# Two layers of attention and gating on one core: a third token buffer, and a new order of gate sums, value sums and copies in the first phase

## What was changed

In the first phase the token buffer has three slots instead of two, and the statistics and the inverse root are taken for segment m + 2 instead of m + 1, later in the segment. TensorE does the first gate sums before the third turn and the last value sums, and the second gate sums before the last turn. ScalarE does the third output copy before the fourth exponent, and the fourth output copy before the half-precision copy (`part0`). VectorE does its work in the order that goes with it, both gate results before the last normalisation, and the first of the second layer's value additions before the second statistics. GpSimd does its remainder (`rest`) directly behind its rotation. Outside the first phase, a copy of the second expert bias is dropped and its source read in its place, two event counters of the experts' scales are made one, and the final phase's slots are counted in pairs.

```diff
-        x = sb("x", [P, 2, TT, D])
+        x = sb("x", [P, NX, TT, D])          # NX = 3
@@ loads
-                load(0)
-                load(1)
+                for m in range(NX):
+                    load(m)
...
-                    if m + 2 < NSEG:
-                        load(m + 2)
+                    if m + NX < NSEG:
+                        load(m + NX)
@@ GpSimd
                 inverse_root(st, 0, 0, "var", "rstd", "xn")
+                inverse_root(st, 1, 0, "var", "rstd", "xn")
                 for m in range(NSEG):
                     if m >= 2:
                         rotate(st, m - 2)
-                    if m + 1 < NSEG:
-                        inverse_root(st, m + 1, 0, "var", "rstd", "xn")
-                    if m >= 2:
                         rest(st, m - 2)
                     inverse_root(st, m, 1, "var1", "rstd1", "xn1")
+                    if m + 2 < NSEG:
+                        inverse_root(st, m + 2, 0, "var", "rstd", "xn")
@@ TensorE
                     turn(m, 1)
+                    gate(m, 0)
+                    turn(m, 2)
                     values(m, 3)
-                    turn(m, 2)
-                    gate(m, 0)
+                    gate(m, 1)
                     turn(m, 3)
-                    gate(m, 1)
                     project1(n, 0)
@@ ScalarE
                     for d in range(ND0):
+                        if d == 3:
+                            out_copy(m, 2)
                         ev.wait(act, "shift", m, d + 1)
                         ev.wait(act, "pv", m, max(2 * (d - 1), 0))
                         ev.done(act.activation(wexp[:, d % 2], shifted[:, d % 2], ACT.Exp, scale=SCALE), "wexp")
-                        if d >= 1:
+                        if d in (1, 2):
                             out_copy(m, d - 1)
...
+                    out_copy(m, 3)
                     if n >= 1:
                         part0(n - 1)
-                    out_copy(m, 3)
@@ VectorE
+                first_norm(st, 1)
...
                     shift(st, m, 3)
+                    normalise(st, m, 1)
                     if n >= 0:
                         low_tokens(st, n)
-                    normalise(st, m, 1)
-                    if more:
-                        first_norm(st, m + 1)
                     normalise(st, m, 2)
                     gated(st, m, 0)
+                    gated(st, m, 1)
                     normalise(st, m, 3)
-                    gated(st, m, 1)
+                    if m + 2 < NSEG:
+                        first_norm(st, m + 2)
                     residual(st, m, 0)
...
                     residual(st, m, 1)
+                    values1(st, n, 0)
                     second_norm(st, m)
-                    values1(st, n, 0)
@@ experts
-                    if c == 0:
-                        ev.wait(dve, "hh", n, 0)
-                        xev.done(dve.tensor_copy(b2now[:, u:u + 1], b2[:, e:e + 1]), "now")
-                        xev.wait(dve, "now", e, 1)
...
-                                                         in1=b2now[:, u], op0=ALU.mult, op1=ALU.add), "oc")
+                                                         in1=b2[:, e], op0=ALU.mult, op1=ALU.add), "oc")
@@ final phase
-                    into.wait(pe, f"slot{k}", n // SLOTS, 2)
+                    into.wait(pe, f"slots{k // 2}", n // SLOTS, 4)
```

More of the change, by code:

```diff
@@ L134, in ps @@
             return ctx.enter_context(nc.psum_tensor("a_" + name, shape, dt))
+        NX = 3
         ident = sb("ident", [P, P])
@@ L227, in layers_phase @@
             qk_out=4 * PART, vj=4, vjc=4, lc=4, v_out=NG, l_out=1)
-        counts.update(x_in0=1, x_in1=1)
-        ev = Events(nc, ctx, "a", counts, {"x_in0", "x_in1", "x1_out", "xn1_out", "qk_out", "v_out", "l_out"})
+        counts.update({f"x_in{k}": 1 for k in range(NX)})
+        ev = Events(nc, ctx, "a", counts, {f"x_in{k}" for k in range(NX)} | { "x1_out", "xn1_out", "qk_out", "v_out", "l_out"})
         consts = ctx.enter_context(nc.semaphore("a_consts"))
@@ L272, in load @@
                     src = io["x"][b, c * SEG:(c + 1) * SEG, :]
-                    ev.done(sp.dma_start(x[:, m % 2], src.rearrange("(t p) d -> p t d", p=P)), f"x_in{m % 2}")
+                    ev.done(sp.dma_start(x[:, m % NX], src.rearrange("(t p) d -> p t d", p=P)), f"x_in{m % NX}")
                 def store_tokens(dst, src, n, name):
@@ L650, in first_normed @@
                     ev.wait(act, "tr", m, 0)
-                    norm_tokens(x[:, m % 2], xn, 0, m, "rstd", "xn")
+                    norm_tokens(x[:, m % NX], xn, 0, m, "rstd", "xn")
                 def second_normed(n):
@@ L946, in residual @@
                     ev.wait(dve, "xn1", m, 0)
-                    st.mark(dve.tensor_tensor(x1[:], x[:, m % 2], ez[:], ALU.add), "x1", m)
+                    st.mark(dve.tensor_tensor(x1[:], x[:, m % NX], ez[:], ALU.add), "x1", m)
                 def low_tokens(st, n):
@@ L988, in first_norm @@
                 def first_norm(st, m):
-                    ev.wait(dve, f"x_in{m % 2}", m // 2, 1)
+                    ev.wait(dve, f"x_in{m % NX}", m // NX, 1)
                     ev.wait(dve, "rstd", m, 0)
-                    find_norm(st, x[:, m % 2], 0, m, "var")
+                    find_norm(st, x[:, m % NX], 0, m, "var")
                 def second_norm(st, m):
@@ L1238, in __init__ @@
         self.restore = sb("restore", [P, 2])
-        self.sev = Events(nc, ctx, "es", dict(part=4, stat=2, sent=1, spread=1, scale=11), {"sent", "spread"},
-                          {"part", "stat", "sent", "spread", "scale"})
+        self.sev = Events(nc, ctx, "es", dict(stat=6, sent=1, spread=1, scale=11), {"sent", "spread"},
+                          {"stat", "sent", "spread", "scale"})
         self.pev = Events(nc, ctx, "ew", dict(w0=2, w1=2, t0=1, t1=1, g0=TT, g1=TT, out0=TT, out1=TT),
                           {"w0", "w1", "t0", "t1", "g0", "g1", "out0", "out1"}, {"g0", "g1", "out0", "out1"})
-        self.xev = Events(nc, ctx, "ex", dict(now=1, wh=4, wl=4, named=1), set())
+        self.xev = Events(nc, ctx, "ex", dict(wh=4, wl=4, named=1), set())
         self.consts = ctx.enter_context(nc.semaphore("e_consts"))
@@ L1271, in part_size @@
         self.sev.done(dve.tensor_reduce(self.part_stat[:, u, j, f:f + 1], self.half_of(w, u, f), AX, ALU.max,
-                                        apply_absolute_value=True), "part")
+                                        apply_absolute_value=True), "stat")
     def sizes(self, dve, e, u):
@@ L1276, in sizes @@
                                         apply_absolute_value=True), "stat")
-        self.sev.wait(dve, "part", e, 4)
+        self.sev.wait(dve, "stat", e, 5)
         self.sev.done(dve.tensor_reduce(self.stat[:, u, 0:3:2], self.part_stat[:, u], AX, ALU.max), "stat")
     def spread_sizes(self, sp, e, u):
-        self.sev.wait(sp, "stat", e, 2)
+        self.sev.wait(sp, "stat", e, 6)
         self.sev.done(sp.dma_start(self.dram["sizes"][u].rearrange("(p k) -> p k", k=3), self.stat[:, u]), "sent")
@@ L1343, in __init__ @@
         self.x1 = [x1[:, k] for k in range(self.HELD)] + [over[1][:, k] for k in range(4)]
-        names = {f"slot{k}" for k in range(self.SLOTS)}
-        self.into = Events(nc, ctx, "fi", dict.fromkeys(sorted(names), 2), names, names)
+        names = {f"slots{k}" for k in range(self.SLOTS // 2)}
+        self.into = Events(nc, ctx, "fi", dict.fromkeys(sorted(names), 4), names, names)
         self.consts = ctx.enter_context(nc.semaphore("f_consts"))
@@ L1352, in load @@
             src = self.dram[name][n * SEG:(n + 1) * SEG, :].rearrange("(t p) d -> p t d", p=P)
-            self.into.done(sp.dma_start(dst[k], src), f"slot{k}")
+            self.into.done(sp.dma_start(dst[k], src), f"slots{k // 2}")
     def load_first(self, sp):
@@ L1918, in experts_phase @@
         og = sb("og", [P, 2, TT, D])
-        b2now = sb("b2now", [P, 2, D])
         tb = ps("tb", [P, DC, SEG])
@@ L1928, in experts_phase @@
         ready = ctx.enter_context(nc.semaphore("e_ready"))
-        passed = ctx.enter_context(nc.semaphore("e_passed"))
         NCHUNK = E * NCH
@@ L2326, in finish @@
                     ev.wait(dve, "w", n, 1)
-                    into.wait(dve, f"slot{k}", n // SLOTS, 2)
+                    into.wait(dve, f"slots{k // 2}", n // SLOTS, 4)
                     done.wait(dve, f"out{b}", n // 2, 0)
```

## The program it belongs to

```python
x = L0_attn_x
xn = _layernorm(x, axis=-1)
s = _L0_attn_ref(xn, Wqkv, Wout)             # 16 heads, segments of 512 queries, every 8th key
g = _silu(_L0_ffn_ref(xn, weight_fp8, ...))  # tokens rounded to fp8, one 256x256 product, bias
x = x + s * g
xn = _layernorm(x, axis=-1)
s = _L1_attn_ref(xn, wq, bq, wk, bk, wv, bv, wo, bo)  # causal, rotary
g = _silu(_L1_ffn_ref(xn, wg, w1, b1, w2, b2))        # 8 experts, the best 2 per token
return x + s * g
```

## Baseline

| what | value |
|---|---|
| median of three runs | 3129.96 us (3125.85 to 3130.57) |
| the profiled execution's own time, its span | 3127.68 us, 3125.9 us |
| busy over the span: TensorE, VectorE, ScalarE, GpSimd | 90%, 84%, 61%, 21% |
| 234 to 312 us, inside the first phase, busy of 78: TensorE, VectorE, ScalarE, GpSimd | 69.37, 69.56, 45.06, 27.93 us |
| granted clock of TensorE in that stretch | 1.00 |
| one segment, from a GpSimd rotation to the next (299.95 to 341.01 us) | 41.06 us |
| 100 to 640 us: TensorE's waits for the output copy, and for the shift | 45.0 us in 27, 11.7 us in 13 |

### Its profile

How to read it: one execution, slowest core, us unless ns; L and a number is a source line. 1 busy time by engine, 2 the same in 40 slices (tenths; PEclk the granted TensorE clock), 3 DMA queues, 4 the chain that set the end, 5 groups by cost and what they waited for, 6 DMA issues and landing times. The chain is left out here.

```text
span 3125.9 us, 65727 instructions
## 1 busy us (share of the span) xinstructions
PE 2827.6 (90%) x26519; PEld 1517.1 (49%) x26520; DVE 2630.9 (84%) x3704; ACT 1919.0 (61%) x3446; POOL 663.6 (21%) x1035
## 2 busy tenths in 40 slices
PE   4888899882799999999999999999989999999987
PEld 3555555551243334333334333333356666666655
DVE  4888888876999999999999999999757787778667
ACT  2555555541388888888888888888844343433335
POOL 1343333342232222100000000000023333333300
PEclk9999999995699999999999999999999999999999
DMA  2233333326221323221122222110322221243247
GB/s 72 64 93 93 91 95 95 89 68 139 52 36 24 56 56 54 56 54 22 39 56 56 54 56 54 18 43 22 100 66 75 79 78 50 79 145 97 98 133 258
DMA packets 254883, 231.71 MB, mean 74 GB/s; under 512 B 62189, under 2 KB 237293, under 8 KB 254317
## 3 DMA queue, kind: packets, MB, share of 16 engines
q1 hardware_dynamic: 238200, 193.91, 24.5%
q0 software_dynamic: 16384, 33.64, 3.5%
HBM read 125.78 MB, written 101.07 MB: 73 GB/s over the span
## 5 line engine op out<-in xcount | busy, mean ns | idle before, releaser
L1812 ACT ACTIVATE at_ex<-at_so 128x512 f32<-128x512 f32 (+1 forms) x2304 | 1181.5, 576 | 331.0 <-PE at_so L1645 160.7
L1850 DVE TENSOR_REDUCE at_best<-at_p 128x2 f32<-128x1024 f32 (+3 forms) x1280 | 1280.9, 1058 | 95.5 <-PE at_p L1665 67.9
L1684 PE MATMUL at_so<-at_qs,at_ks 50*128 50x512 f16 (+3 forms) x2560 | 721.5, 351 | 11.7 <-ACT at_ex L1812 6.6
L1665 PE MATMUL at_p<-at_ks,at_qs 48*128 48x512 f16 (+3 forms) x2560 | 673.4, 357 | 57.0 <-DVE at_best L1850 54.6
L1755 PE MATMUL at_so<-at_ex,at_vs 128*32 128x256 f32 (+2 forms) x8704 | 695.8, 392 | 0.0
L2069 ACT ACTIVATE e_hh<-e_hb,e_b1act,e_shrink 128x512 f16<-128x512 f32 x256 | 199.1, 778 | 390.1 <-PE e_hb L2006 390.1
L1684 PEld LDWEIGHTS at_so<-at_qs,at_ks 50*128 50x128 f16 x2560 | 186.0, 93 | 469.1 <-ACT at_ex L1812 407.7
L1318 POOL DMA_INDIRECT e_xg<-s_xn,e_token x128 | 123.3, 964 | 1228.8 <-DVE e_token L1313 1049.4
L2035 PE MATMUL e_ob<-e_w2h,e_hh 128*128 128x256 f16 x1024 | 279.5, 273 | 12.4 <-DVE e_hl L2144 12.3
L1755 PEld LDWEIGHTS at_so<-at_ex,at_vs 128*32 128x32 f32 x8704 | 171.7, 108 | 226.4 <-issue 113.6
L2037 PE MATMUL e_ob<-e_w2h,e_hl 128*128 128x256 f16 x1024 | 279.2, 273 | 0.0
(11 more groups left out here) (280 smaller groups left out, 4236.4 us busy)
## 6 DMA issues: line engine op xcount, KB each, us to landing
s_v<-a_v SPq DMA_DIRECT2D x64, 256.0 KB, 3.0
s_qk<-a_part SPq DMA_DIRECT2D x128, 128.0 KB, 2.4
at_vs<-s_v SPq DMA_DIRECT2D x32, 512.0 KB, 10.6
s_eo<-at_empty SPq DMA_DIRECT2D x16, 1024.0 KB, 7.6
e_w<-w SPq DMA_DIRECT2D x16, 1024.0 KB, 8.9
f_rows<-s_eo SPq DMA_DIRECT2D x32, 512.0 KB, 7.2
at_qs<-s_qk SPq DMA_DIRECT2D x96, 128.0 KB, 4.4
at_ks<-s_qk SPq DMA_DIRECT2D x96, 128.0 KB, 7.2
```

What stands on the lines that cost most here:

```text
L1665: last = pe.matmul(out, qs[rows, buf, p, qt * P:(qt + 1) * P], ks[rows, buf, p, ch * SEG:ch * SEG + w], start=True, stop=ch != qc)
L1684: last = pe.matmul(so[:, v % NST, at:at + w], ks[rows, r, p, kt * P:(kt + 1) * P], qs[rows, r, p, q0:q0 + w], start=True, stop=not diag)
L1812: ev.done(act.activation(ex[:, v % NE, 0:width], so[:, v % NST, 0:width], ACT.Exp, scale=exp_scale), "ex")
L1850: last = dve.tensor_reduce(best[:, row:row + PAIRS * TT + 1:PAIRS * TT, ch], p1[:, at % NP1, :, to:to + w], AX, ALU.max)
```

## Timing with the edit

Change in run time: -1.0%.

| | before | after |
|---|---|---|
| median of four runs each | 3129.51 us | 3096.76 us (3093.45 to 3098.64) |
| ratio, 95% interval | | 0.9896 [0.9879, 0.9913] |
| the profiled execution's span | 3125.9 us | 3091.6 us |
| busy over the span: TensorE, VectorE, ScalarE, GpSimd | 90%, 84%, 61%, 21% | 91%, 84%, 62%, 23% |
| mean segment: VectorE's predicated copy, one in each of 16 segments, first to last, by 15 | (668.1 - 54.3) / 15 = 40.92 us | (639.9 - 55.2) / 15 = 38.98 us |

The kernel is 32.8 us faster by the medians. Of the 34.3 us between the two spans, 33.5 us are there when the second phase takes its first exponent; all later phases together differ by under 1 us.

What follows compares the result with a forecast made beforehand. TensorE and VectorE were taken to share the pace of the first phase's sixteen segments, each about 41 us; 1.7 us saved in about 15 segments gives 26 us, so 3104 us was predicted, range 3084 to 3123.

Steps and rivals of the forecast that it cites:

- The hole in TensorE's work in front of the last value sums: First phase, attention half: 1.47 us of gate work fills TensorE's 2.22 us wait; 1.5 us off its path per segment.
- TensorE's gain counts only as far as VectorE becomes faster by as much: First-phase segments: VectorE's gain must match TensorE's 1.5 us, or TensorE will only wait elsewhere.
- The fear that VectorE would hand on the heads later: First phase, slower case: VectorE waits on both gates before the last normalisation; half a microsecond per segment lost, 3138 us, chance 0.06.
- A shorter product of gate and tanh: First phase, VectorE: the 2.82 us product, no longer meeting GpSimd's remainder, gets 1.4 us shorter per segment.
- VectorE's sum: First phase, per segment: shorter product and shorter projection wait, less a new wait, put at net 1.5 to 2 us.
- a new wait: First phase, VectorE: the second gate result and last normalisation come later in the new order, costing about 1 us.
- GpSimd's remainder can simply go in front of its inverse root: First phase: the remainder, no longer behind the inverse root, ends before the product of gate and tanh starts; 1.4 us off.
- VectorE's 0.96 us wait for the output projection: First phase, per segment: this wait should shrink by the time that TensorE gains.
- The changes in the other phases, put at nothing: Dropped bias copies, merged counts and pairwise waits gain nothing: they sit beside busy engines or behind loads long done.

## Looking back

### Why the sum came out, and which of its terms did not

The main cause: TensorE's path from the fourth shift to the output projection became 1.95 us shorter in each segment, 11.58 to 9.63 us, because its gate sums now fill the time in which it waited 2.22 us for an output copy. In a middle segment 0.19 us of that is given back behind the projection, so the segment went from 41.06 to 39.30 us, 1.76 us less. The first two intervals between segments became 3.16 and 3.05 us shorter: in the kernel before, gate sums in those segments took 2.65 and 2.60 us, at or near the lower level of TensorE's clock (granted 0.51 from 62.8 to 68.1 us and 0.55 from 102.3 to 105.9 us), and in the kernel after 1.47 us. Over 15 intervals this makes 29.1 of the 34.3 us between the two spans; 1.6 us more come in the last segment up to its projection and 3.7 us behind it, 0.9 us are lost ahead of the first segment, and the rest of the program differs by under 1 us. Put back alone, the old order of gate sums, value sums and copies took the changed kernel to 3132.91 us, slower than before by a tenth of a per cent; so none of the net gain is there without that order. TensorE's and ScalarE's parts of that order were not tried apart.

The forecast gain of 1.7 us in each of 15 segments, 26 us, is near the measured 1.76 us of a middle segment, and that is partly luck. It was reached by taking TensorE's gain too low and by counting a shorter product on VectorE that turned out to be worth nothing; that the whole came out 7 us larger is due to the first two intervals and the end of the phase, which the sum did not treat apart.

Point by point:

- **The hole in TensorE's work in front of the last value sums, to be filled by gate sums and put at 1.5 us.** The mechanism was right and the size was low. In the kernel before TensorE waited 2.22 us there; after, it waits 0.56 us in front of the gate sums and not at all in front of the value sums, 1.66 us less. The remaining 0.3 us (1.95 - 1.66) come from the order behind it: from the start of what follows the hole to the start of the second layer's projection, 312.67 - 307.87 = 4.80 us became 298.34 - 293.81 = 4.53 us. That behind the projection 0.19 us is given back was not foreseen.
- **TensorE's gain counts only as far as VectorE becomes faster by as much.** Right in one part. With TensorE's and ScalarE's order alone, and VectorE's program as it was, the kernel before came to 3107.54 us, 21 of the 33 us. Most of the rest needs VectorE's order: with only the statistics put back in front of the third normalisation the changed kernel took 3107.27 us. There TensorE waits 0.44 us for a normalisation, and the output projection starts 0.88 us later behind the fourth shift than in the changed kernel (10.51 against 9.63 us). The fear that VectorE would hand on the heads later did not come true: TensorE starts to turn them 299.82 - 292.44 = 7.38 us behind the fourth shift, and did so 314.14 - 304.83 = 9.31 us behind it before.
- **A shorter product of gate and tanh, counted as 1.4 us of VectorE's gain.** This step failed. The product did fall from 2.82 to 1.22 us, since GpSimd's remainder now ends in front of it, but its length set nothing. VectorE's sum was also added up wrongly: 1.4 us for the product and at most 0.96 us for the wait for the output projection, less 1 us for a new wait, is at most 1.4 us and not 1.5 to 2. With the product held again, at 2.25 us, by putting it in front of the statistics, the kernel took 3096.83 us, the same as the change; with the product at 1.22 us and TensorE's old order it was no faster than before. What counts on VectorE is what TensorE waits for ahead of the projection, the normalisations and the gate results, and the product is not among them.
- **GpSimd's remainder can simply go in front of its inverse root.** The prediction did not see what this stands on. Moved alone on the kernel before, it made it 41 us slower (3169.55 us), because it then held an addition of the statistics on VectorE for 2.12 us in front of the third normalisation; TensorE waited 2.08 us behind it, and gate sums at a lower clock followed. Together with the new order of sums but with two buffers and statistics one segment ahead, it was 70 us slower (3198.28 us), because the inverse root behind it came late and ScalarE waited 5.91 us for it. In the changed kernel, where the statistics are taken two segments ahead, neither is there: the addition takes 0.17 to 0.23 us, and in the middle segments ScalarE does not wait for the root. That the distance of two segments is what removes the second loss is the reading of these runs; the third buffer by itself, and the changed kernel with the remainder behind the root, were not tried.
- **VectorE's 0.96 us wait for the output projection should shrink by what TensorE gains.** It did not: it stands between the projection's two halves and is 0.96 us after as before. The wait of about 1 us for the second gate result that was expected on VectorE is there (1.05 us).
- **The end of the phase was not in the sum.** From the start of the last output projection to the turn of the last segment's tokens it took 706.88 - 685.58 = 21.30 us before and 673.38 - 655.77 = 17.61 us after. With TensorE's and ScalarE's old order put back on the changed kernel it is 17.59 us too, and with their new order alone on the kernel before 687.03 - 665.68 = 21.35 us, so this part belongs to VectorE's, GpSimd's and the buffers' side. In the traces the first value addition there starts 5.84 us instead of 8.05 us behind the projection, now that it stands in front of the second statistics. VectorE's half of the rotation then starts ahead of GpSimd's and takes 1.22 us in each of its first two steps, where it took 2.57 and 3.35 us beside GpSimd's before; the last value addition behind them, and with it ScalarE's second normalisation, came later for that. That this is the cause was read from the lines below (before, then after), not isolated.

```profile
698.36 2.57 DVE L965 TENSOR_TENSOR a_rot<-a_qk,a_rope 128x1024 f32<-128x1024 f32 x1
700.86 3.35 DVE L966 TENSOR_TENSOR a_prod<-a_qk,a_rope 128x1024 f32<-128x1024 f32 x1
...
706.88 1.97 PE L441 MATMUL a_tb<-a_ident,a_xn 128*128 128x128 f32 x8 [6.36 <-ACT a_xn L645]
```

```profile
666.58 1.22 DVE L968 TENSOR_TENSOR a_rot<-a_qk,a_rope 128x1024 f32<-128x1024 f32 x1
667.71 1.22 DVE L969 TENSOR_TENSOR a_prod<-a_qk,a_rope 128x1024 f32<-128x1024 f32 x1
...
673.38 1.97 PE L442 MATMUL a_tb<-a_ident,a_xn 128*128 128x128 f32 x8 [4.64 <-ACT a_xn L646]
```

- **The changes in the other phases, put at nothing.** Held: first to last expert activation 700.2 us before and 698.7 us after, and from the last one to the end of the kernel 0.8 us the other way.

### What to carry to other kernels

When two engines are both nearly always busy, take the stretch of a loop whose length differs between two kernels, mark its two ends on the engine that closes it, and ask for every instruction whether that engine waits for it; an instruction made 1.6 us shorter counted nothing here because nobody waited for it. Before an instruction is moved earlier on a side engine, list what stands behind it on that engine and what runs at that time on the engine that it can hold. Here a third buffer went with statistics taken two segments ahead, which gave the inverse root behind the moved work time to come; what a buffer more is worth by itself no run shows.

### What the runs showed of the hardware that was not expected

- GpSimd and VectorE held each other in this kernel, and the one that started first ran through. In the kernel before the product started 0.40 us behind GpSimd's remainder and ended 1.07 us behind its end; where it started first (304.06 us, with the order of sums alone), GpSimd's next small instruction took 1.13 us instead of 0.20. The Trainium skill, "SBUF — State Buffer", section "Who interferes with whom", says that a VectorE instruction with two SBUF inputs contends with a GpSimd instruction that reads SBUF, and that the order of issue decides which of them blocks. The trace agrees: the product, whose two inputs lie in SBUF, took 2.82 us behind the remainder's start and 1.22 us without it.
- A small instruction was held like a large one: an addition on 128x4 elements went from 0.17 to 2.12 us. The statistics themselves were not held: four of them took 1.40 us beside the remainder (299.48 us), and 1.40 us without it in the second statistics of the kernel before (322.10 us).
- TensorE's clock made some waits a longer loss. With GpSimd's remainder moved alone, TensorE waited 2.22 us in front of the last value sums and again 2.08 us in front of its last turn, and the second gate sums then took 2.73 us instead of 1.47. In the kernel before, with waits of 1.06 and 2.22 us in each segment, the granted clock was 1.00 from 116.6 to 640 us; but behind the same waits in the second segment it was 0.55 from 102.3 to 105.9 us, and the gate sums there took 2.60 us. In the changed kernel, where TensorE's longest wait between 100 and 640 us is 1.1 us, it was 1.00 from 56.8 to 640 us. The second segment of the kernel before:

```profile
101.27 1.16 PE L498 MATMUL a_ob<-a_wexp,a_vbd 128*64 128x512 f32 x4 [2.23 <-ACT a_oT L662]
102.36 1.12 PE L506 MATMUL a_kv<-a_ident,a_oT 128*128 128x128 f32 x4
103.27 2.60 PE L517 MATMUL a_pb<-a_wf_piece,a_xq 128*128 128x256 bf16 x12
```

The stretches of the kernel with the remainder moved alone (us, busy us of TensorE, weight loads, VectorE, ScalarE, GpSimd, then the granted clock, DMA share, GB/s) show the clock at the lower of its two levels, 1.2 instead of 2.4 GHz:

```profile
318.00:326.00 8.00, 4.36 (x28) 2.21 (x24) 7.79 (x18) 4.01 (x4) 4.87 (x4) 1.00 0.14 38
...
327.50:328.50 1.00, 1.00 (x7) 0.72 (x5) 0.68 (x2) 0.40 (x1) 0.67 (x5) 0.50 0.00 0
...
330.50:334.00 3.50, 3.50 (x20) 2.84 (x20) 2.80 (x3) 2.73 (x5) 0.00 (x0) 1.00 0.00 0
```
